# Interaction tower on one core: X0 stored by field, layer 1 from five loaded blocks, stores reordered behind the X2 copy

## What was changed

X0 is stored in DRAM as 24 rows, one per field, by one DMA a unit (before: three DMAs that wrote 32 half-sorted rows). `rx` holds two blocks of fields instead of three, and layer 1 uses the first of them twice; `x0i` is loaded in the order in which TensorE turns it, so that ScalarE's three sorting copies a unit go. `rx` has four buffers instead of three. A unit is loaded by 3 + 4 + 1 DMAs. The `ax` of unit 0 is loaded over ScalarE's queue. The stores stand behind the copy of X2 of the unit before, TensorE does the outer sums and the turning of X0 ahead of the first layer 2 matmuls of a unit, and SWITCH is 6. The ids and weights are reordered on the host to fit.

```diff
-SWITCH = 7
+SWITCH = 6
 WARM = 10
 FIRST_STORES = 3
-START_STORES = {0: 3, 1: 4, 6: 9, 7: 10, 8: 11}
-MID_STORES = {4: 7, 5: 8, 8: 12, 9: 13, 10: 14, 11: 15, 12: 16, 13: 17}
-END_STORES = {2: 5, 3: 6}
-PIECES = [1] + [2] * 3 + [4] * 3 + [2] * 11
+EARLY_STORES = {3: 5, 4: 6, 5: 7, 6: 9, 7: 10, 8: 11, 9: 12}
+LATE_STORES = {0: 3, 1: 4, 5: 8, 9: 13, 10: 14, 11: 15, 12: 16, 13: 17}
 UB = max(SIZES)
 NS = UB // 2 * D
 NU = 2 * NS
-U, V, I, J = 8, 16, 3, 4
+U, W, G, I, J = 8, 8, 2, 3, 4
+V = G * W
 ROW = UB * I * D
+BO = 16
+BY_V, BY_U = G + 1, I + 1
 COLS = B * F // 128
-AXB, RXB, XCB = 4, 3, 6
+AXB, RXB, X0B = 4, 4, 4
...
         def rows_of(u):
-            m = SIZES[u] * I * D
-            return x0_rows[u][0:V * m].rearrange("(v m) -> v m", m=m)
-
-        def store(eng, u, parts=(0, 1)):
+
+            m = SIZES[u] * D
+            return x0_rows[u][0:F * m].rearrange("(f m) -> f m", m=m)
+
+        def store(eng, u):
 
             n = SIZES[u]
-            eng.wait_ge(gathered[u], 16 * I * n // 16)
+            nb = n // BO
+            eng.wait_ge(gathered[u], 16 * I * nb)
             first = STARTS[u] * F // 128
-            src = emb[:, first:first + I * n // 16].rearrange("p (h i) d -> p h (i d)", i=I)
-            dst = rows_of(u).rearrange("(c h a) (b n) -> c (a b) h n", c=2, h=n // 16, b=n)
-            if 0 in parts:
-                eng.dma_start(dst[0], src).then_inc(stored[u], 16)
-            if 1 in parts:
-                eng.dma_start(dst[1][:, :, 0:2 * D], src[:, :, D:3 * D]).then_inc(stored_again[u], 16)
-                eng.dma_start(dst[1][:, :, 2 * D:3 * D], src[:, :, 0:D]).then_inc(stored_again[u], 16)
+            src = emb[:, first:first + I * nb].rearrange("p (i b) d -> p i (b d)", i=I)
+            dst = x0_rows[u][0:F * n * D].rearrange("(i p x) -> p i x", i=I, x=nb * D)
+            eng.dma_start(dst, src).then_inc(stored[u], 16)
+
+        def load_by_v(eng, u):
+
+            m = SIZES[u] * D
+            rows = rows_of(u)
+            for at, first, k in ((slice(0, 64), 0, 0), (slice(64, 128), W, 0), (slice(0, 128), 2 * W, 1)):
+                src = rows[first:first + W].rearrange("(a w) n -> a w n", a=1)
+                eng.dma_start(rx[at, u % RXB, k * m:(k + 1) * m],
+                              src.to_broadcast([(at.stop - at.start) // W, W, m])).then_inc(rx_in[u % RXB], 16)
+
+        def load_by_u(eng, u):
+
+            m = SIZES[u] * D
+            rows = rows_of(u)
+            for i, at, first in ((0, slice(0, 128), 0), (1, slice(0, 128), U),
+                                 (2, slice(0, 64), 2 * U), (2, slice(64, 128), 0)):
+                k = (at.stop - at.start) // W
+                src = rows[first:first + k].rearrange("u (a n) -> u a n", a=1)
+                eng.dma_start(ax[at, u % AXB, i * m:(i + 1) * m], src.to_broadcast([k, W, m]))\
+                    .then_inc(ax_in[u % AXB], 16)
...
             def load(u):
-
-                m = SIZES[u] * I * D
-                rows = rows_of(u)
-                piece = m // PIECES[u]
-                parts = [slice(k * piece, (k + 1) * piece) for k in range(PIECES[u])]
-
-                def by_v():
-                    sp.wait_ge(stored[u], 16)
-                    sp.wait_ge(stored_again[u], 32)
-                    if u >= RXB:
-                        sp.wait_ge(z1_done, u - RXB + 1)
-                    for at in parts:
-                        src = rows[:, at].rearrange("v (a n) -> v a n", a=1).to_broadcast([V, U, piece])
-                        sp.dma_start(rx[:, u % RXB, at], src).then_inc(rx_in[u % RXB], 16)
-
-                def by_u():
-                    sp.wait_ge(stored[u], 16)
-                    if u >= AXB:
-                        sp.wait_ge(z2_done, products(u - AXB, I - 1))
-                    for at in parts:
-                        src = rows[0:U, at].rearrange("(a u) n -> a u n", a=1).to_broadcast([V, U, piece])
-                        sp.dma_start(ax[:, u % AXB, at], src).then_inc(ax_in[u % AXB], 16)
-
-                if u == 0:
-                    by_u()
-                    by_v()
-                else:
-                    by_v()
-                    by_u()
-                if u >= XCB:
-                    sp.wait_ge(x0_sorted, u - XCB + 1)
-                q = SIZES[u] // GB
-                sp.dma_start(x0c[0:q * U, u % XCB].rearrange("p b i d -> p (b i d)"),
-                             rows[0:U].rearrange("u (q n) -> q u n", q=q)).then_inc(x0c_in[u % XCB], 16)
+                sp.wait_ge(stored[u], 16)
+                if u >= RXB:
+                    sp.wait_ge(z1_done, u - RXB + 1)
+                load_by_v(sp, u)
+                if u >= AXB:
+                    sp.wait_ge(z2_done, products(u - AXB, I - 1))
+                if u > 0:
+                    load_by_u(sp, u)
+                if u >= X0B:
+                    sp.wait_ge(x0_turned, u - X0B + 1)
+                k = F * SIZES[u] // GB
+                sp.dma_start(x0i[0:k, u % X0B], rows_of(u).rearrange("f (q n) -> (f q) n", n=GB * D))\
+                    .then_inc(x0i_in[u % X0B], 16)
...
-            store(sp, 0, parts=(1,))
...
             def layer1(u):
-                n = SIZES[u]
-                m = n * I * D
-                dve.wait_ge(rx_in[u % RXB], landed(u, RXB))
-                dve.wait_ge(ax_in[u % AXB], landed(u, AXB))
+                m = SIZES[u] * D
+                dve.wait_ge(rx_in[u % RXB], landed(u, RXB, BY_V))
+                dve.wait_ge(ax_in[u % AXB], landed(u, AXB, BY_U))
                 if u >= 2:
                     dve.wait_ge(l1_done, u - 1)
-                nc.vector.tensor_tensor(z1[:, u % 2, :, 0:n * D].rearrange("p i (b d) -> p i b d", d=D),
-                                        ax[:, u % AXB, 0:m].rearrange("p (b i d) -> p i b d", i=I, d=D),
-                                        rx[:, u % RXB, 0:m].rearrange("p (b i d) -> p i b d", i=I, d=D),
-                                        ALU.mult).then_inc(z1_done, 1)
+                left = ax[:, u % AXB, 0:I * m].rearrange("p (i x) -> p i x", i=I)
+                right = rx[:, u % RXB, 0:2 * m].rearrange("p (k x) -> p k x", k=2)
+                nc.vector.tensor_tensor(z1[:, u % 2, 0:2, 0:m], left[:, 0:2], right[:, 0:1].to_broadcast([128, 2, m]),
+                                        ALU.mult)
+                nc.vector.tensor_tensor(z1[:, u % 2, 2, 0:m], left[:, 2], right[:, 1], ALU.mult).then_inc(z1_done, 1)
...
             def x0_by_column(u):
-                pe.wait_ge(x0_sorted, u + 1)
+                k = F * SIZES[u] // GB
+                pe.wait_ge(x0i_in[u % X0B], landed(u, X0B, 1))
                 if u >= 1:
                     pe.wait_ge(bd_done, u)
-                if u >= 2:
-                    pe.wait_ge(g_copied, u - 1)
-                mm = nc.tensor.transpose(ps7[:, 4 * GC:4 * GC + I * 32], x0i[:].rearrange("p b d -> p (b d)"),
-                                         eye_sb[0:I * 32, 0:I * 32])
-                mm.then_inc(x0_turned, 1)
+                nc.tensor.transpose(ps7[:, 4 * GC:4 * GC + k], x0i[0:k, u % X0B], eye_sb[0:k, 0:k])\
+                    .then_inc(x0_turned, 1)
...
-            def outer_sums(u, built):
+            def outer_sums(u):
                 groups = SIZES[u] // 16
-                pe.wait_ge(bd_done, built)
+                pe.wait_ge(bd_done, min(u + 2, UNITS))
...
             for u in range(UNITS):
                 if u >= 1:
                     main2(u - 1, 2)
+                if u >= 2:
+                    outer_sums(u - 2)
+                x0_by_column(u)
                 if SWITCH < u < LAST:
                     main1(u + 1)
                 main2(u, 0)
-                if u >= 2:
-                    outer_sums(u - 2, u)
-                if u == LAST:
+                if u >= 1:
                     x2_by_column(u - 1)
-                    x0_by_column(u)
                 main2(u, 1)
                 if u <= SWITCH:
                     main1(u + 1)
                 if u < LAST:
-                    if u >= 1:
-                        x2_by_column(u - 1)
-                    x0_by_column(u)
                     replicate(u + 1)
-            outer_sums(LAST - 1, UNITS)
+            outer_sums(LAST - 1)
             main2(LAST, 2)
...
-            def x0_sort(u):
-                q = SIZES[u] // GB
-                act.wait_ge(x0c_in[u % XCB], 16 * (u // XCB + 1))
-                if u == 0:
-                    act.wait_ge(x0i_zeroed, 1)
-                if u >= 1:
-                    act.wait_ge(x0_turned, u)
-                for i in range(I):
-                    cp = copy(x0i[i * 32:i * 32 + q * U], x0c[0:q * U, u % XCB, :, i])
-                cp.then_inc(x0_sorted, 1)
...
+                act.wait_ge(x0_turned, min(u + 3, UNITS))
...
+            store(act, 0)
+            act.wait_ge(stored[0], 16)
+            load_by_u(act, 0)
             for u in range(1, FIRST_STORES):
                 store(act, u)
             x1_copy(0)
```

(100 more changed lines are left out.)

## The program it belongs to

```python
e = stack([tbl_f[ids[:, f]] for f in range(24)], axis=1)     # X0: (512, 24, 16)
Xk = X0
for W in (W0, W1, W2):                                       # 64 outputs each
    Xk = einsum('bfd,bhd,fho->bod', X0, Xk, W.reshape(24, Xk.shape[1], 64))
    outs.append(Xk.sum(axis=2))
h = concat(outs + [dense_ctx], axis=1)                       # (512, 208)
h = relu(h @ W_top1 + b_top1); h = relu(h @ W_top2 + b_top2); y = h @ W_top3
```

## The kernel as it stood

| what | value |
|---|---|
| median of 3 runs (lowest to highest) | 210.18 us (209.73 to 210.58) |
| profiled execution, its time / its span | 209.91 us / 208.1 us |
| TensorE matmul busy | 179.2 us (86%) |
| VectorE busy | 146.1 us (70%) |
| ScalarE busy | 79.8 us (38%) |
| GpSimd busy (its last gather ends at about 132 us) | 101.4 us (49%) |
| VectorE idle before layer 2 products, ended by `ring` | 19.6 us |
| VectorE: one layer 1 product 128x1536 / one layer 2 product 128x2048 / one reduction | 1.75 / 2.28 / 0.41 us |
| ScalarE: `x0i<-x0c`, 54 copies | 16.4 us |
| main load queue (q1) | 14674 packets, 28.25 MB |
| store queue (q10) | 12864 packets, 1.55 MB |

### Its profile

The page is one execution under the profiler, slowest core; times in us unless marked ns, Lnnn a source line. Parts: engine busy times, 40 slices in busy tenths (PEclk is TensorE's granted clock), DMA queues, the critical chain, the costliest instruction groups (busy, mean ns, idle before and its releaser), DMA issues.

```text
span 208.1 us, 4516 instructions
## 1 busy us (share of the span) xinstructions
PE 179.2 (86%) x1790; PEld 121.4 (58%) x1790; DVE 146.1 (70%) x107; ACT 79.8 (38%) x277; POOL 101.4 (49%) x100
## 2 busy tenths in 40 slices
PE   0094939966989598999999999999999998899995
PEld 0082838763646374657676676766667675556541
DVE  1004680894979895979999999998999979610213
ACT  3000333463271526263617545364454545620310
POOL 3777777787878787887878777500000000000000
PEclk9999696999999999999999999999999999999999
DMA  4375767658589494968869699599679300000000
GB/s 109 79 171 133 229 166 179 157 146 213 166 224 257 94 256 88 274 141 220 232 134 274 143 245 242 122 251 260 143 196 283 102 3 0 0 3 0 0 0 0
DMA packets 30630, 30.88 MB, mean 148 GB/s; under 512 B 16817, under 2 KB 24113, under 8 KB 30610
## 3 DMA queue, kind: packets, MB, share of 16 engines
q1 hardware_dynamic: 14674, 28.25, 49.5%
q10 hardware_dynamic: 12864, 1.55, 5.5%
q0 software_dynamic: 3072, 0.79, 4.0%
HBM read 29.01 MB, written 1.57 MB: 147 GB/s over the span
## 4 chain that ended last, share of the span: by engine, by line
PE 42%; POOL 24%; DMA 15%; issue 8%; DVE 4%; ACT 3%; SPq 2%; ACTq 2%; DVEq 0%
POOL emb L205 24%; PE x_ps L327 19%; DMA x_rows<-emb 8%; DMA ax<-x_rows 4%; PE ps L361 4%; PE x_ps L303 4%; PE x_ps L431 3%; DVE z L233 3%; PE ring L315 3%; PE x_ps L414 3%; PE ring L368 2%; ACT bd L491 2%; DMA emb<-table,idx_sb 2%; PE ring L425 2%; PE ps L347 1%
## 5 line engine op out<-in xcount | busy, mean ns | idle before, releaser
L233 DVE TENSOR_TENSOR z<-ring,ax 128x2048 f32<-128x2048 f32 (+1 forms) x54 | 108.2, 2046 | 19.6 <-PE ring L315 19.6
L205 POOL DMA_INDIRECT emb<-table,idx_sb x96 | 101.2, 1054 | 31.7 <-issue 29.0
L327 PE MATMUL x_ps<-z,w_sb 128*64 128x256 f32 (+1 forms) x864 | 96.6, 368 | 14.1 <-ACT x_sb L446 10.3
L327 PEld LDWEIGHTS x_ps<-z,w_sb 128*64 128x64 f32 x864 | 60.9, 142 | 40.6 <-ACT x_sb L446 15.3
L219 DVE TENSOR_TENSOR z<-ax,rx 128x1536 f32<-128x1536 f32 (+1 forms) x18 | 28.5, 1582 | 15.8 <-DMA rx<-x_rows 11.8
L491 ACT ACTIVATE bd<-ps,mask_sb 128x96 f32<-128x96 f32 (+1 forms) x144 | 35.4, 438 | 0.3 <-PE ps L338 0.2
L446 ACT ACTIVATE x_sb<-x_ps 128x256 f32<-128x256 f32 (+1 forms) x36 | 13.3, 369 | 54.0 <-PE x_ps L303 36.7
L303 PE MATMUL x_ps<-z,w_sb 128*64 128x256 f32 (+1 forms) x216 | 24.3, 361 | 0.4 <-DVE z L219 0.4
L315 PE MATMUL ring<-x_sb,sel_sb 32*128 32x256 f32 (+1 forms) x288 | 18.9, 377 | 1.7 <-ACT x_sb L446 0.9
L303 PEld LDWEIGHTS x_ps<-z,w_sb 128*64 128x64 f32 x216 | 15.3, 141 | 6.8 <-DVE z L219 1.0
L446 ACT ACTIVATE g_sb<-ps 128x416 f32<-128x416 f32 (+1 forms) x18 | 8.6, 479 | 26.1 <-PE ps L361 24.9
(11 more groups left out here) (31 smaller groups left out, 44.1 us busy)
## 6 DMA issues: line engine op xcount, KB each, us to landing
ax<-x_rows SPq DMA_DIRECT2D x23, 384.0 KB
rx<-x_rows SPq DMA_DIRECT2D x23, 384.0 KB
rx<-x_rows SPq DMA_DIRECT2D x18, 192.0 KB
ax<-x_rows SPq DMA_DIRECT2D x18, 192.0 KB
emb<-table,idx_sb POOLq DMA_INDIRECT x96, 2.5
w_sb<-w SPq DMA_DIRECT2D x2, 384.0 KB, 5.0
x_rows<-emb ACTq DMA_DIRECT2D x14, 48.0 KB, 3.6
x0c<-x_rows SPq DMA_DIRECT2D x14, 48.0 KB
```

What stands on the lines that cost most here:

```text
L205: nc.gpsimd.indirect_dma_start(out=emb[:, g, :], out_offset=None, in_=table[:, :], in_offset=bass.IndirectOffsetOnAxis(ap=idx_sb[:, g:g + ...
L233: nc.vector.tensor_tensor(z2[:, u % 2, i, 0:J * n * D].rearrange("p (j s n) -> p j s n", j=J, s=2), right[:, :, :, 0:n // 2 * D], left, AL ...
L327: mm = nc.tensor.matmul(x2_ps[s * H:(s + 1) * H, 0:ns], w1_sb[:, i, j], z2[:, u % 2, i, at], start=(i == 0 and j == 0), stop=(i == I - 1 a ...
```

## Expected

TensorE and VectorE were taken as full from 100 us on, with time to gain before 92 us, where VectorE waits for X1; 4.5 + 7 - 4 + 0.5 + 1 = 9 us, taken as 8: 202 us, 198 to 207 in 8 of 10 cases.

## Timing with the edit

New time over old: 1.032, so slower.

The changed kernel takes 217.31 us (median of 4 runs, 216.71 to 217.57) against 210.38 us for the kernel before on the same chip (209.73 to 211.4): ratio 1.032, 95% interval 1.028 to 1.037. It is slower by 7 us, where 202 us was forecast. Its profiled execution took 217.38 us, with a span of 215.6 us. In what follows a kernel's time is the median of all its executions, while a ratio and its interval leave out executions more than 1.5% above the kernel's fastest.

The account below looks back on a forecast made before the run.

Parts of the forecast that it names:

- fewer loaded bytes and fewer ScalarE copies are worth nothing there by themselves: From 100 us on, with TensorE busy 29.88 of 30 us and VectorE 29.11, these savings alone bring no time.
- the gathers and one copy of X1: Unit 9's gathers land only at 70.5 us, with unit 7's X1 copy behind that store: 4 us given back.
- The forecast gain of the store behind the X2 copy: At unit 2, X1 copy at about 29.5 us and products at 30.7 instead of 35.94: some 4.5 us gained.
- 4.5 + 7 - 4 + 0.5: Unit 2 gains 4.5 us, units 3 to 7 another 7, late gathers take back 4, unit 0's loads give 0.5.
- The step that the change leaves the work of TensorE and VectorE as it is, at 9.15 us a unit: From 100 us on both engines are full and keep their work, 9.15 us a unit, so nothing is left to gain.
- The tail: At the end, the last unit's diagonal, built earlier than the last matmuls, frees about 1 us.
- Unit 0's two queues: At the start, loading unit 0 over two queues gives about 0.5 us.
- The strongest way to be slower: Late loads, and X0's turning before layer 2 holding TensorE some 0.3 us a unit: about 213 us; slower 0.08.

## Afterwards

### Why the prediction was wrong

**The main cause.** Four of the seven loads of a unit (two halves of the right factor, two of the left one) were cut to 64 partitions with an outermost dimension of 8, and such a load uses only half of the 16 DMA engines: with all loads cut so, the trace has 8 packets of the load queue in flight for 66% of the time and never more than 10, where the kernel before had 10 or more for 79% of the time. These four loads carry 512 KB of a unit's 1280 KB. By an estimate from the sizes, taking it that they all use the same half, that half gets 512 + 768/2 = 896 KB a unit, where before it got 1536/2 = 768 KB: the change reduced the bytes by 17% and raised the load of the engines that decide by 17%. The 16 arrivals of one store speak for the same half: eight came by 76.80 us, eight only from 80.30 us on. With the same bytes and the same number of DMAs, but all 128 partitions in each (one half of them with other fields than the layer needs), the kernel takes 206.4 us instead of 217.3. The kernel before, with all of its loads cut this way, takes 277.85 us. The prediction said that "fewer loaded bytes and fewer ScalarE copies are worth nothing there by themselves" and took it that fewer bytes could do no harm. It never asked over how many engines a load is spread. That is the step that failed.

**The second condition.** The width alone does not give 217 us. With the same narrow loads in the order of before (its stores, its SWITCH and its order on TensorE), the kernel takes 209.25 us, with executions from 206.9 to 211.1. The changed order issues several stores later (with the same loads, that of unit 7 at 61.06 us against 52.94 in the old order and that of unit 12 at 104.50 us against 95.94; units 12 and 13 within 3.5 us of each other), and a load that is slow and late at once is waited for: VectorE stands still for 4.94 us before layer 1 of unit 12 and 3.52 us before that of unit 8. Late stores alone do not do it: with wide loads in the changed order those of units 7 and 12 come at 57.35 and 98.10 us, and no layer 1 waits after unit 8. With the stores alone moved back, the median falls from 217.3 to 210.4 us, though with executions from 208.0 to 217.1; with SWITCH alone put back to 7 (layer 1 of unit 8 behind two products of unit 7 again) it takes 214.75 us. What decides between a 208 us and a 217 us execution is open. Apart from the gathers and one copy of X1, the prediction put the moved stores at nothing.

| loads | order of before | changed order |
|---|---|---|
| old layout, 16 engines | 210.4 to 211.2 | 212.7 |
| by field, 64-partition loads | 209.25 (206.9 to 211.1) | 217.3 |
| by field, 128-partition loads | 205.1 | 206.4 |

**The forecast gain of the store behind the X2 copy** (4.5 us at unit 2) was real: 35.94 to 31.21 us, 4.7 us, and 4.2 us still at unit 4. But it is not worth that at the end. The changed order with wide loads stands 5.2 us ahead of before at unit 8 (86.53 against 91.71 us), of the 8 us that the sum had by then (4.5 + 7 - 4 + 0.5), and 2.4 us ahead at unit 17 (169.76 against 172.16).

**The step that the change leaves the work of TensorE and VectorE as it is, at 9.15 us a unit, was mis-sized.** The kernel before needs 8.94 us a unit from unit 8 to 17 ((172.16 - 91.71)/9); the changed order needs 9.32 us, with the same matmuls, 0.45 us above the 8.87 us of the order of before where TensorE never waits. Transposes now stand in front of a layer 1 and a layer 2 group, which take 0.15 us more each there (1.45 against 1.29 us, 1.88 against 1.73), and the transpose of X0 takes 0.14 us more. Over nine units that is 3.4 us by (9.32 - 8.94) x 9, close to the 2.8 us that were lost between units 8 and 17. I had read a busy TensorE as a fixed length of work and not asked what an order costs on it. In the traces of the kernel before and of both kernels with wide loads the dearer groups follow matmuls whose weights have another form (32\*128, 96\*128 or 128\*128, where the layers have 128\*64). That this is the reason was read from kernels that differ in more than that; it was not tried by itself.

**The tail** (the diagonal of the last unit, built earlier, was to free 1 us) was right: from unit 17's first product to the end the kernel before takes 35.9 us (208.1 - 172.16) and the changed one 34.9 (215.6 - 180.67), 1 us as forecast. The diagonal of the last unit no longer stands in front of the last matmuls. Unit 0's two queues gave 0.06 us at layer 1 (15.83 to 15.77 us) and 0.6 us at the first layer 2 product; 0.5 was forecast.

**The strongest way to be slower** that the prediction gave (it ends at about 213 us) named late loads, but as TensorE held up by the turning of X0, 0.3 us a unit. Late they were; who waited was VectorE before layer 1 (15.1 us in six waits), and the reason was not the number of DMAs or the 2 KB rows: with packets smaller still, and the same number of DMAs, the kernel with wide loads takes 206.4 us.

### What to carry to other kernels

When a load is cut or reordered, look at the outermost dimension of both sides before counting bytes: 8 rows there meant half of the engines here, and the total moved did not tell. In a trace, count the packets in flight on the load queue: with narrow loads alone mostly 8, where the kernel before mostly had 10 or more. A DMA share near 0.5 while somebody waits is only a first sign: it was 0.46 in the changed kernel's wait of 3.52 us, but also 0.32 in a wait of 1.86 us with wide loads, where the load was just ending. A transfer that becomes slower is priced together with the lead it is given: the same narrow loads cost 3 to 4 us in the order of before and 11 us in the changed order, whose stores are issued later. And an engine that is the bottleneck has to be timed per unit in the new order, since the same matmuls took 8.87 us in one order and 9.32 us in the other.

### What the runs showed of the hardware

A store of 48 KB landed after 9.83 us beside narrow loads, with eight of its 16 arrivals by 76.80 us and the other eight from 80.30 us on, and after 5.04 us in the same place beside wide loads: here a transfer over all engines was as late as the most loaded of them. Packets of the narrow loads moved no slower (6144 bytes in 361 ns, against 3072 bytes in 183 ns), but only about 8 at a time. The same 1.5 MB a unit ran at 143 GB/s with a DMA share of 0.59 over 64-partition loads (100 to 140 us), and at 217 GB/s with a share of 0.90 in the kernel before (100 to 130 us). A group of layer matmuls took about 0.15 us more behind a transpose (1.45 and 1.88 us) than behind another layer group or the outer sums (1.29 and 1.73 us); behind the replication it took 1.88 us too. The weights of the transposes and of the replication have another form than those of the layers and the outer sums; that the change of form is the cause was not tried.
